# A two-layer vision tower on one core: the position bias of the first attention goes from VectorE to TensorE

### Which function is being tuned?

```python
# x: (64, 64, 64) after a layer norm; 64 windows of 64 tokens, 8 heads of 8
qkv = x @ w_qkv + b_qkv
q, k, v = ...
attn = einsum('nhqd,nhkd->nhqk', q, k) * HEAD_DIM ** (-0.5)
rel_idx = clip(pos[None, :] - pos[:, None] + (WINDOW - 1), 0, 2 * WINDOW - 2)
bias = rel_pos_bias[:, rel_idx]
attn = softmax(attn + bias[None], axis=-1)
out = einsum('nhqk,nhkd->nhqd', attn, v)
...
return out @ w_proj + b_proj
```

### What was edited?

TensorE now writes the negated bias into the score banks ahead of the scores. In `tokenize` the bias is split into three bf16 parts: the first in 64 partitions, the second in the other 64, the third in 64 partitions of a second tile; a 0/1 matrix (`bias_pick`) adds them and copies them to both windows. Two bf16 matmuls per half of the heads write it with `start`, and the scores are accumulated on top, with the factor -8^-0.5 moved into the query weights. Minima and exponentials read PSUM; the SBUF tile of scores is gone. The scores of four heads take one of three banks in rotation, and minima, exponentials and their semaphores go by halves. The turned probabilities have one bank where they had two, with one zero matmul where there were three. ScalarE's loop over the tiles is unrolled.

```diff
-    k.relbias = mem.sb("relbias", [P, NH, WIN])
+    k.bias_parts = mem.sb("bias_parts", [P, 2, NH * WIN], BF16)
+    k.bias_pick = mem.sb("bias_pick", [P, 2, WIN], BF16)
...
+            pool.wait_ge(bias_part, 2)
+            pool.tensor_tensor(left[:], bias[:], k.bias_parts[:, 0, :], ALU.subtract).then_inc(bias_left, 1)
+            pool.wait_ge(bias_part, 4)
+            pool.wait_ge(bias_left, 1)
+            pool.tensor_tensor(bias[0:WIN, :], left[0:WIN, :], k.bias_parts[0:WIN, 1, :], ALU.subtract)\
+                .then_inc(bias_left, 1)
+
...
+            raw = bias_ps[:].rearrange("q h j -> q (h j)")
             act.wait_ge(bias_turned, 1)
-            act.activation(k.relbias[:], bias_ps[:], ACT.Copy)
+            act.activation(bias[:], raw, ACT.Copy, scale=-1.0).then_inc(bias_part, 1)
+            act.activation(k.bias_parts[:, 0, :], raw, ACT.Copy, scale=-1.0).then_inc(bias_part, 1)
+            act.wait_ge(bias_left, 1)
+            act.activation(k.bias_parts[WIN:P, 0, :], left[WIN:P, :], ACT.Copy).then_inc(bias_part, 1)
+            act.activation(k.bias_parts[0:WIN, 1, :], left[0:WIN, :], ACT.Copy).then_inc(bias_part, 1)
+            act.wait_ge(bias_left, 2)
+            act.activation(k.bias_parts[0:WIN, 1, :], bias[0:WIN, :], ACT.Copy)
 
...
+            dve.wait_ge(folds, 1)
+            dve.tensor_copy(k.bias_pick[:], bc_at(k.fold[:], 1, 2))
...
-    sc = [mem.sb(f"wa_scores{b}", [P, NH, WIN]) for b in range(2)]
...
-    s_ps = mem.ps("wa_s_ps", [P, 2, 2, NH // 2, WIN])[:, :, 0]
-    t_ps = [mem.ps(f"wa_t_ps{b}", [P, NH // 2, P]) for b in range(2)]
+    s_ps = [mem.ps(f"wa_s_ps{x}", [P, 512])[:, 0:256].rearrange("p (h j) -> p h j", j=WIN) for x in range(3)]
+    t_ps = [mem.ps("wa_t_ps", [P, NH // 2, P])] * 2
...
+    def bank(c, g):
+
+        return s_ps[(2 * c + g) % 3]
+
...
-                if c:
-
-                    pe.wait_ge(biased, c)
                 pe.sem_inc(k.pe_passed, 1)
                 for g in range(2):
                     for r in range(2):
                         dims = slice(r * D + g * D // 2, r * D + (g + 1) * D // 2)
-                        ins = pe.matmul(s_ps[r * WIN:(r + 1) * WIN, g], qk[b][dims, 0, :], kbd[b][dims])
-                ins.then_inc(scores_done, 1)
+                        ins = pe.matmul(bank(c, g)[r * WIN:(r + 1) * WIN], qk[b][dims, 0, :], kbd[b][dims],
+                                        start=False, stop=True, skip_group_check=True)
+                    ins.then_inc(scores_done, 1)
+
+            def bias(c, g):
+
+                if 2 * c + g > 2:
+                    pe.wait_ge(exp_done, 2 * c + g - 2)
+                pick, part = k.bias_pick[:].rearrange("k t q -> k (t q)"), slice(g * 4 * WIN, (g + 1) * 4 * WIN)
+                for x, rows in enumerate((P, WIN)):
+                    pe.matmul(bank(c, g).rearrange("p h j -> p (h j)"), pick[0:rows], k.bias_parts[0:rows, x, part],
+                              start=x == 0, stop=False, skip_group_check=True)
 
...
             def turn(c, b, first):
-                if not first:
-                    pe.wait_ge(probsT_ready, c - 1)
-                for _ in range(3):
-                    pe.matmul(t_ps[b][:], zeros[:, 0:P], zeros[:, 0:512])
-                pe.wait_ge(exp_done, c + 1)
+                if c:
+                    pe.wait_ge(probsT_ready, c)
+                pe.matmul(t_ps[b][:], zeros[:, 0:P], zeros[:, 0:512])
+                pe.wait_ge(exp_done, 2 * c + 2)
...
                 turn(c, b, first)
                 if not end:
+                    bias(c + 2, 0)
...
                 if not end:
+                    bias(c + 2, 1)
                     scores(c + 2, b, False)
...
+            for c, g in ((0, 0), (0, 1), (1, 0)):
+                bias(c, g)
...
-                act.wait_ge(max_done, c + 1)
                 if not first:
                     act.wait_ge(probs_turned, c - 1)
-                for h in range(NH):
-                    ins = act.activation(pr[b][:, h, :], sc[b][:, h, :], ACT.Exp, bias=mx[b][:, h:h + 1], scale=-1.0)
-                ins.then_inc(exp_done, 1)
+                for g in range(2):
+                    act.wait_ge(max_done, 2 * c + g + 1)
+                    for h in range(4 * g, 4 * g + 4):
+                        ins = act.activation(pr[b][:, h, :], bank(c, g)[:, h % 4, :], ACT.Exp, bias=mx[b][:, h:h + 1],
+                                             scale=-1.0)
+                    ins.then_inc(exp_done, 1)
 
...
-            with act.Fori(1, n // 2 - 1) as i:
-                for b in range(2):
-                    step(2 * i + b, b)
+            for c in range(2, n - 2):
+                step(c, c % 2)
...
-            def bias(c, b, first):
-                dve.wait_ge(scores_done, c + 1)
+            def least(c, b, first):
                 if not first:
 
-                    dve.wait_ge(exp_done, c - 1)
-                dve.scalar_tensor_tensor(sc[b][:].rearrange("p (g h) j -> p g (h j)", g=2),
-                                         s_ps.rearrange("p g h j -> p g (h j)"), -float(HD) ** -0.5,
-                                         k.relbias[:].rearrange("p (g h) j -> p g (h j)", g=2), ALU.mult,
-                                         ALU.subtract).then_inc(biased, 1)
-                dve.wait_ge(biased, c + 1)
-                dve.tensor_reduce(mx[b][:], sc[b][:], AX.X, ALU.min).then_inc(max_done, 1)
+                    dve.wait_ge(exp_done, 2 * c - 2)
+                for g in range(2):
+                    dve.wait_ge(scores_done, 2 * c + g + 1)
+                    dve.tensor_reduce(mx[b][:, 4 * g:4 * g + 4], bank(c, g), AX.X, ALU.min).then_inc(max_done, 1)
 
...
+            dve.tensor_scalar(k.wqkv[:, 0:D], k.wqkv[:, 0:D], -float(HD) ** -0.5, None, ALU.mult)\
+               .then_inc(queries_scaled, 1)
```

More of the change, by code:

```diff
@@ L268, in tokenize @@
     reverse = mem.sb("reverse", [WIN, 2, WIN])
+    bias, left = (mem.sb(f"bias_{x}", [P, NH * WIN]) for x in ("negated", "left"))
     loaded = [mem.sem(f"images_loaded{c}") for c in range(n)]
@@ L276, in tokenize @@
         mem.sem(x) for x in ("wtok_turned", "wtok_ready", "window_bias_turned", "folds_made"))
+    bias_part, bias_left = mem.sem("window_bias_part"), mem.sem("window_bias_left")
     cut, turned, copied, mapped, saved = (
@@ L578, in window_attention @@
     edges.stage(mem)
-    s_ps = mem.ps("wa_s_ps", [P, 2, 2, NH // 2, WIN])[:, :, 0]
-    t_ps = [mem.ps(f"wa_t_ps{b}", [P, NH // 2, P]) for b in range(2)]
+    s_ps = [mem.ps(f"wa_s_ps{x}", [P, 512])[:, 0:256].rearrange("p (h j) -> p h j", j=WIN) for x in range(3)]
+    t_ps = [mem.ps("wa_t_ps", [P, NH // 2, P])] * 2
     o_ps = [mem.ps(f"wa_o_ps{b}", [P, 512]) for b in range(2)]
-    names = ("qkv_done", "qk_ready", "kbd_ready", "v0_ready", "vbd_ready", "scores_done", "biased",
+    names = ("qkv_done", "qk_ready", "kbd_ready", "v0_ready", "vbd_ready", "scores_done", "queries_scaled",
              "max_done", "exp_done", "rsum_done", "probs_turned", "probsT_ready",
              "o_done", "o_scaled", "o_turned", "oT_ready", "proj_done", "added", "zeroed", "ones", "mask_ready")
-    (qkv_done, qk_ready, kbd_ready, v0_ready, vbd_ready, scores_done, biased, max_done,
+    (qkv_done, qk_ready, kbd_ready, v0_ready, vbd_ready, scores_done, queries_scaled, max_done,
      exp_done, rsum_done, probs_turned, probsT_ready, o_done, o_scaled, o_turned, oT_ready,
@@ L602, in keys @@
                 if not first:
-                    pool.wait_ge(scores_done, c - 1)
+                    pool.wait_ge(scores_done, 2 * c - 2)
                 pool.tensor_tensor(kbd[b][:], bc_at(qk[b][:, 1, :], 1, NH // 2),
@@ L692, in step @@
                 if not end:
+                    bias(c + 2, 1)
                     scores(c + 2, b, False)
                 edges.multiply(pe, c, k)
+            for c, g in ((0, 0), (0, 1), (1, 0)):
+                bias(c, g)
             pe.wait_ge(ones, 6)
+            pe.wait_ge(queries_scaled, 1)
             qkv(0, 0, True)
@@ L700, in _ @@
             scores(0, 0, True)
+            bias(1, 1)
             scores(1, 1, True)
@@ L718, in queries @@
                 if not first:
-                    act.wait_ge(scores_done, c - 1)
+                    act.wait_ge(scores_done, 2 * c - 2)
                 act.activation(qk[b][:].rearrange("d j s -> d (j s)"), qkv_ps[b][:, 0:2 * WIN],
@@ L820, in _ @@
             for b in range(2):
-                bias(b, b, True)
+                least(b, b, True)
             for c in range(n):
@@ L831, in _ @@
                 if c + 2 < n:
-                    bias(c + 2, b, False)
+                    least(c + 2, b, False)
             add(n - 1, 1)
```

### What does the profiler show before the change?

How to read it: one execution, slowest core, us unless ns; L and a number is a source line. 1 busy time by engine, 2 the same in 40 slices (tenths; PEclk the granted TensorE clock), 3 DMA queues, 4 the chain that set the end, 5 groups by cost and what they waited for, 6 DMA issues and landing times. The chain is left out here.

```text
span 732.3 us, 12721 instructions
## 1 busy us (share of the span) xinstructions
PE 528.1 (72%) x4411; PEld 309.5 (42%) x4411; DVE 536.4 (73%) x1266; ACT 351.2 (48%) x824; POOL 265.6 (36%) x336
## 2 busy tenths in 40 slices
PE   4806969499999795474488276467379859888985
PEld 3703636367777481222244243223256535223322
DVE  5996997999986674779988889778724456467552
ACT  2225436277678431545344335276534445555553
POOL 6003101011111025777778778720321103144434
PEclk9997558689999885555567659659779957799998
DMA  6200000000000005111111111000000000000001
GB/s 200 49 0 1 1 0 2 1 2 2 2 1 3 3 6 83 22 35 41 24 25 40 24 25 41 9 4 1 1 1 2 0 0 1 1 0 2 14 15 30
DMA packets 28634, 13.08 MB, mean 18 GB/s; under 512 B 22080, under 2 KB 25761, under 8 KB 28322
## 3 DMA queue, kind: packets, MB, share of 16 engines
q1 hardware_dynamic: 23842, 10.82, 6.0%
q0 software_dynamic: 4736, 1.51, 2.3%
HBM read 10.77 MB, written 1.54 MB: 17 GB/s over the span
## 5 line engine op out<-in xcount | busy, mean ns | idle before, releaser
L1571 POOL DMA_INDIRECT edge_scratch<-src_rows_dram,slot_src_index x144 | 151.7, 1053 | 46.6 <-issue 43.1
L605 POOL TENSOR_TENSOR wa_kbd<-wa_qk,wa_headmask 128x256 f32<-128x256 f32 x32 | 21.7, 678 | 152.7 <-ACT wa_qk L721 152.7
L740 ACT ACTIVATE wa_probs<-wa_scores,wa_max 128x64 f32<-128x64 f32 x256 | 64.3, 336 | 4.9 <-DVE wa_max L790 4.9
L2042 DVE SCALAR_TENSOR_TENSOR moe_weighted<-moe_y_ps,moe_b_cols,moe_G 128x512 f32<-128x512 f32 x32 | 24.0, 751 | 42.9 <-ACT moe_G L2015 40.7
L2101 POOL TENSOR_TENSOR moe_acc<-moe_acc,moe_weighted 128x512 f32<-128x512 f32 x28 | 37.8, 1349 | 47.4 <-DVE moe_weighted L2042 47.3
L2001 ACT ACTIVATE moe_hidden<-moe_h_ps,moe_b_cols 128x1024 f32<-128x1024 f32 x32 | 35.5, 1113 | 37.1 <-PE moe_h_ps L1933 37.1
L1755 PE MATMUL moe_h_ps<-xT,moe_w 65*128 65x512 f32 x64 | 52.4, 964 | 0.0
L491 POOL TENSOR_TENSOR ln_xs<-xn,ln_stats 128x256 f32<-128x256 f32 x24 | 14.5, 612 | 96.2 <-DVE ln_stats L451 86.6
L1747 PE MATMUL edge_acc<-edge_scratch 128*64 128x64 bf16 x672 | 20.5, 225 | 32.0 <-DVE edge_scratch L118 32.0
L1933 PE MATMUL moe_h_ps<-xT_halves,moe_w 64*128 64x512 f32 x128 | 40.2, 711 | 0.6 <-PEq L430 0.6
L1941 PE MATMUL moe_y_ps<-moe_hidden,moe_w 128*64 128x512 f32 x128 | 36.7, 650 | 4.1 <-ACT moe_hidden L2001 2.3
(11 more groups left out here) (411 smaller groups left out, 1390.9 us busy)
## 6 DMA issues: line engine op xcount, KB each, us to landing
edge_onehot_T<-slot_lo_dram SPq DMA_DIRECT2D x16, 288.0 KB, 3.2
edge_scratch<-src_rows_dram,slot_src_index POOLq DMA_INDIRECT x144
edge_scratch<-in_L_ffn_edge_index SPq DMA_DIRECT2D x2, 1024.0 KB, 6.2
xrow<-in_x SPq DMA_DIRECT2D x4, 256.0 KB, 7.7
out_h<-h SPq DMA_DIRECT2D x4, 256.0 KB, 2.6
moe_w<-in_L_ffn_W SPq DMA_DIRECT2D x3, 256.0 KB
src_rows_dram<-src_rows SPq DMA_DIRECT2D x1, 320.0 KB
moe_w<-in_L_ffn_W SPq DMA_DIRECT2D x2, 128.0 KB
```

The lines of the kernel that those rows point to most:

```text
L740: ins = act.activation(pr[b][:, h, :], sc[b][:, h, :], ACT.Exp, bias=mx[b][:, h:h + 1], scale=-1.0)
L1571: pool.indirect_dma_start(gs[b][:, j, :], None, srow_dram, bass.IndirectOffsetOnAxis(edges.src_index[:, x:x + 1], axis=0))\
```

### What were the times without the change?

| | |
|---|---|
| median of three runs | 736.76 us (732.44 to 739.74) |
| span of the profiled execution | 732.3 us |
| TensorE busy | 528.1 us (72%) |
| VectorE busy | 536.4 us (73%) |
| ScalarE busy | 351.2 us (48%) |
| GpSimd busy | 265.6 us (36%) |
| first attention | about 65 to 243 us |

### What happened to the run time?

The kernel now needs 1.8% more time.

The changed kernel takes 743.09 us in the median of 20 runs (737.62 to 752.96), the kernel before 736.88 us (725.27 to 748.84). The ratio is 1.018 with a 95% interval of 1.0141 to 1.022; it counts only the runs within 1.5% of the fastest of their kernel, 7 of 20 before and 17 of 20 after, and so lies above the 1.008 of the two medians. The change made the kernel slower by about 1 to 2%; 727 us had been predicted.

A forecast was written before the change was run, and what follows sets the result against it. VectorE was taken to bound most of the first attention, TensorE with the turn through ScalarE its end. Gains of 5.7 + 4.5 us, less 0.2 for an extra copy, gave 10 us: 727 us, range 715 to 738.

The forecast's parts named there:

- Where the limit lies: First attention, about 65 to 243 us: VectorE sets most of it; from 210 us TensorE with the turn through ScalarE.
- What VectorE is relieved of: VectorE, each tile: addition goes, one minimum becomes two halves of 425 ns; 1,372 falls to 850 ns, a gain of 0.52 us.
- The zero matmuls: TensorE, each tile: two of three zero matmuls go, 0.54 us of the 0.81 us for three.
- The bias matmuls: TensorE, each tile: four matmuls of half the zero matmuls' columns come, about 0.54 us, so TensorE comes out even.
- A gain of 0.35 us a tile: 13 tiles from 150 to 210 us, TensorE close behind VectorE: about 0.35 us each, 4.5 us together.
- ScalarE: ScalarE, each tile: the eight exponentials stay at 2.02 us.
- The feared wait: TensorE's second bias matmul awaits exponentials, 0.9 us exposed in 21 later tiles: 19 us lost, 750 us; slower by over 1%: 0.14.
- The early tiles: First 11 tiles, before 150 us: each gains all of VectorE's 0.52 us, 5.7 us together.

### Why was the prediction wrong?

The main cause of the slowdown is what the change does to TensorE's queue: four bias matmuls a tile come in, two zero matmuls go out. With only TensorE's queue altered in the kernel before (two zero matmuls of 512 columns a tile out, four of 256 columns in), and VectorE still adding the bias, the kernel took 746.95 us against 737.63, ratio 1.0142 (1.0094 to 1.0190). The whole change has 1.018 (1.0141 to 1.022), and 1.0109 (1.0028 to 1.0191) in a second measurement of four runs, 747.29 us against 736.42. With two of the four bias matmuls of a tile left out, the changed kernel took 737.44 us instead of 747.29; with all four out, 735.2, no gain over the 737.63 of before that is clear of noise. In the last 18 of the 32 tiles, at full clock, the changed kernel loses 0.27 us a tile, 4.9 us in all; there the longer queue is what is shown: 0.19 us came with TensorE's queue alone, and 0.40 went with two of the four bias matmuls. The rest of the loss, 4.5 us in a second profile of the changed kernel, falls in the first 13 tiles and has a second candidate, the clock.

- **Where the limit lies.** The prediction held VectorE to be what sets most of the stage, with TensorE close behind, and TensorE alone near the end. Too much was given to VectorE: it had 18.79 of 20 us late in the stage, but TensorE's queue had no gap there either. After the change VectorE waited for TensorE's scores ahead of its minima, 19.0 us in total where it had been 2.7.
- **What VectorE is relieved of: right.** 0.85 us a tile was forecast for the two half minima, and twice 418 ns were measured, where minimum and addition had cost 1.37. It did not become time.
- **The zero matmuls: near, in part by luck.** 0.54 us a tile was forecast for the two taken out, two thirds of the recorded 0.81 us. By the distance between starts they give back 0.43 us. The trace has 0.53 us for edge lists, zeros and turn together; the other 0.10 us is the turn, which a bias matmul now follows sooner.
- **The bias matmuls: the step that failed.** They were priced at 0.54 us a tile, half a zero matmul's duration each, so that TensorE would come out even. The starts in the queue show 0.42 + 0.43 = 0.85 us: 0.21 us each, as much as one of 512 columns. The three zero matmuls, recorded as 0.81 us, hold up the next instruction by 0.64 us, 0.21 us each. Leaving out two of the four bias matmuls shortened the period by 0.40 us, from 4.67 to 4.27. So TensorE did not come out even but 0.32 us a tile longer, 4.75 against 4.43 us in one tile of each without a gap, and 0.27 in the mean of the last 18 tiles, 4.67 against 4.40. A gain of 0.35 us a tile had been booked for 13 of the later tiles.
- **ScalarE: missed, without effect.** The eight exponentials were to stay at 2.02 us; from PSUM they take 1.70. TensorE's queue hides it.
- **The feared wait: wrong.** The way to a slower kernel that was named, the second pair of bias matmuls waiting up to 0.9 us a tile for the exponentials, hardly occurs: 0.3 us in total between 90 and 275 us, 2.7 us in four waits over the whole stage.
- **The early tiles: the gain did not come.** 0.52 us was booked for each of 11 tiles. From ScalarE's copy of the turned probabilities of tile 0 to that of tile 13 the changed kernel took 98.18 us in the profile of the result and 93.30 in a second one, against 88.76 before. Tiles 8 to 10, where VectorE works on long lists, took 20.48 us in the second profile instead of 22.28, but the kernel before with one zero matmul instead of three, whose VectorE is not relieved, took 18.73 there, so that this is not shown to be the gain. In the bursts between the lists TensorE sets the pace, often at half clock, where a pair of bias matmuls took 0.68 us.
- **The clock was not in the sum.** With two zero matmuls taken out of the kernel before, and nothing else, the clock stayed at half from 110 to 160 us, where it had been 0.71 and then 0.96; the kernel took 743.27 us against 736.42 (ratio 1.0062, 1.0007 to 1.0117), and the first 13 tiles 95.33 us against 88.76. The changed kernel without any bias matmul had half clock from 110 to 150 us too and took 92.49. So a loss in the first 13 tiles appears without the bias matmuls. In the whole change the mean clock over the whole kernel is about as before (0.755 to 0.775 against 0.748 to 0.784), and with the three zero matmuls back in the first 13 tiles, and the clock at 0.71 from 110 to 150 us, it still took 748.91 us. So the clock alone does not make the verdict. It goes with the spread of single runs: of 20 of the changed kernel the four with the lowest clock (0.740 to 0.757) took 747.28 to 752.96 us, the three with the highest (0.775 to 0.778) 739.10 to 743.14.

What stays open is how the loss in the first 13 tiles divides between queue and clock: the clock there differs between executions of one kernel. The code behind this stage, unchanged, from its last addition to `h` to the end, took 481 to 492 us in the profiled executions, so single spans can't settle it.

### What carries over to other kernels?

Price a matmul by the distance between starts in a queue without gaps, not by its recorded duration, and not in proportion to its columns: here 256 columns took the 0.21 us of 512. Before work is moved to an engine, look whether it has gaps where the other one is busy; a busy share of 94% on the engine to be relieved says nothing if the one that takes the work has 100%. And what looks like filler, zero matmuls here, may be holding the clock: ask what replaces it before it goes.

### What was not expected of the hardware?

- A matmul of 256 bf16 columns with its own weight load took 0.21 us in the queue at full clock, the same as one of 512 columns, also with a load (0.64 us for three). With zeros in both, in the trace of the kernel before with only TensorE's queue altered, it was 0.21 us for one of 512 columns (173.54 to 173.75) and 0.41 for two of 256 (174.19 to 174.60).
- A larger busy time went with the lower clock: from 110 to 150 us 0.50 was granted with 35.42 of 40 us busy in one execution of the changed kernel, and 0.71 with 30.73 in the kernel before. The records are longer at half clock (a pair of bias matmuls 0.74 us against 0.48), so busy time can't be compared across the two.
- Exponentials of 64 columns took 311 ns from PSUM and 336 ns from SBUF in the mean, and eight 1.70 against 2.02 us.
